# A fused attention and Fourier layer: the head as a pipeline with one slot per token tile, and a mixed order of output tiles in the last head pair

### What is the reference?

```python
# x: (8, 4096, 1024) float32; 16 heads of 64
xn = _layernorm(x, axis=-1)
q = (xn @ Wq.T + bq)   # -> heads; k and v in the same way
scores = einsum('bhqd,bhkd->bhqk', q, k) / 8
attn = softmax(scores)
out = einsum('bhqk,bhkd->bhqd', attn, v)   # -> (8, 4096, 1024)
attention = out @ Wo.T + bo
x_freq = fft(xn, axis=-1)
y = real(ifft(einsum('bnd,do->bno', x_freq, w_freq), axis=-1)) + bias
result = x + attention + y
```

### What does the change do?

The head's plan has 32 entries, one for a token tile, in place of 8 entries for four tiles: of block b the four entries hold the K job (and Q 0), the first V job, the second V job, and nothing (or Q 1). TensorE runs a loop over slots: in slot t it does the transposes of tile t, on even slots the value products of one step, then the jobs of entry t-4, then the scores of unit t-5. The normalisation of odd tiles moves to ScalarE, as an Identity activation with scale rstd and bias -mean*rstd; that bias comes from one small VectorE operation per odd tile. The Ln and Exp that make rstd handle two tiles at a time. The evacuation of the first pair's K jobs moves from VectorE to ScalarE, with a semaphore of its own. The x tiles have 7 buffers for 6, the normalised tiles 2 for 4. In the plan of the last pair, after every second O2 job stands one of the jobs left in `back` (O1), where before eight O2 jobs stood together.

```diff
@@ -81,17 +83,24 @@
     def _end(self, j):
         if self.jobs[j][0] != "Z":
             self.fil_ord[j] = len(self.fil_ord)
-        self.con_ord[j] = len(self.con_ord)
+        if self.jobs[j][0] == "K" and self.jobs[j][1] == 0:
+            self.key_ord[j] = len(self.key_ord)
+        else:
+            self.con_ord[j] = len(self.con_ord)
 
     def _build(self):
         for b in range(8):
-            here = []
-            for kind in ([("K", 0, b)] + ([("Q", b)] if b < 2 else [])
-                         + [("V", 0, 2 * b), ("V", 0, 2 * b + 1)]):
-                j = self._begin(kind)
-                self._end(j)
-                here.append(j)
-            self.head.append(here)
+            here = [[("K", 0, b)], [("V", 0, 2 * b)], [("V", 0, 2 * b + 1)], []]
+            if b == 0:
+                here[0].append(("Q", 0))
+            if b == 1:
+                here[3].append(("Q", 1))
+            for kinds in here:
+                self.head.append([])
+                for kind in kinds:
+                    j = self._begin(kind)
+                    self._end(j)
+                    self.head[-1].append(j)
         todo = []
         dft = []
         for cp in range(2):
@@ -150,7 +159,12 @@
                 if p < 6 or (p == 6 and qs >= 2):
                     first.append(("K", p + 1, qs))
             if p == 7 and qs >= 1 and d == 4:
-                back = [("O2", 8 * (qs - 1) + i) for i in range(8)] + back
+                mixed = []
+                for i in range(8):
+                    mixed.append(("O2", 8 * (qs - 1) + i))
+                    if i % 2 and back:
+                        mixed.append(back.pop(0))
+                back = mixed + back
             if s >= NST - 1:
                 credit = min(credit + SLOTS_A_STEP, CREDIT_MAX)
                 time = min(time + CHORE_A_STEP, 1.5)
...
@@ -296,9 +311,9 @@
     xh16 = XH.bitcast(F16)
     EO = [xh16[:, i * 512:(i + 1) * 512] for i in range(2)]
     UB = xh16[:, 1024:3072]
-    x_a = SL[:, 2 * 4096:5 * 4096].bitcast(F32)
-    XT = [x_a[:, i * 1024:(i + 1) * 1024] for i in range(6)]
-    XN = [SL[:, 5 * 4096 + i * 1024:5 * 4096 + (i + 1) * 1024] for i in range(4)]
+    x_a = SL[:, 2 * 4096:5 * 4096 + 2048].bitcast(F32)
+    XT = [x_a[:, i * 1024:(i + 1) * 1024] for i in range(NXT)]
+    XN = [SL[:, 5 * 4096 + 2048 + i * 1024:5 * 4096 + 3072 + i * 1024] for i in range(2)]
 
     def ub(c, a):
         return UB[:, ((a % 2) * 2 + c) * 512:((a % 2) * 2 + c + 1) * 512]
...
@@ -354,6 +372,18 @@
 
         blk = stack.enter_context(nc.Block())
 
+        def wait_normed(eng, t):
+            if t % 2:
+                eng.wait_ge(s_xo, t // 2 + 1)
+            else:
+                eng.wait_ge(s_xn, t // 2 + 1)
+
+        def wait_consumed(eng, j):
+            if j in plan.key_ord:
+                eng.wait_ge(s_key, plan.key_ord[j] + 1)
+            else:
+                eng.wait_ge(s_con2, plan.con_ord[j] + 1)
+
         def adds_at(s):
 
             g, d = divmod(s, NST)
...
@@ -509,26 +539,24 @@
                     sums(plan.z_at[s])
 
             te.wait_ge(s_id, 16)
-            for t in range(4):
-                transposes(t)
-            te.wait_ge(s_con, 3 * 16)
-            te.wait_ge(s_bz, 2 * 16)
-            for b in range(8):
-                te.wait_ge(s_xt, 4 * b + 4)
-                for j in plan.head[b]:
-                    for i in range(plan.n_slots(jobs[j])):
-                        filler(j, i)
-                if b == 0:
-                    scores(0)
-                    scores(1)
-                else:
-                    step(2 * b - 1)
-                if b < 7:
-                    transposes(4 * b + 4)
-                step(2 * b)
-                if b < 7:
-                    for t in range(4 * b + 5, 4 * b + 8):
-                        transposes(t)
+            for t in range(NTT + 5):
+                if t < NTT:
+                    transposes(t)
+                if t == 4:
+                    te.wait_ge(s_con, 3 * 16)
+                    te.wait_ge(s_bz, 2 * 16)
+                if t >= 8 and t % 2 == 0:
+                    te.wait_ge(s_ex, t - 6)
+                    values(t - 8)
+                    values(t - 7)
+                if 4 <= t < NTT + 4:
+                    if t % 4 == 0:
+                        te.wait_ge(s_xt, t)
+                    for j in plan.head[t - 4]:
+                        for i in range(plan.n_slots(jobs[j])):
+                            filler(j, i)
+                if t >= 5:
+                    scores(t - 5)
             for s in range(15, NSTEP):
                 step(s)
             now, at = plan.open_at_end
@@ -547,14 +575,31 @@
 
             def rstd(t):
                 c = t % 8
-                sc.wait_ge(s_st, 3 * (t + 1))
-                sc.activation(LNV[:, c:c + 1], MV[:, 2 * c + 1:2 * c + 2], AF.Ln,
+                sc.wait_ge(s_st, 3 * (t + 2))
+                sc.activation(LNV[:, c:c + 2], MV[:, 2 * c + 1:2 * c + 4:2], AF.Ln,
                               bias=EPSB).then_inc(s_rs, 1)
-                sc.wait_ge(s_rs, 2 * t + 1)
+                sc.wait_ge(s_rs, t + 1)
                 if t >= 8:
-                    sc.wait_ge(s_xn, t - 7)
-                sc.activation(RSTD[:, c:c + 1], LNV[:, c:c + 1], AF.Exp,
+                    wait_normed(sc, t - 8)
+                    wait_normed(sc, t - 7)
+                sc.activation(RSTD[:, c:c + 2], LNV[:, c:c + 2], AF.Exp,
                               scale=-0.5).then_inc(s_rs, 1)
+
+            def normed(t):
+                c = t % 8
+                sc.wait_ge(s_nm, t // 2 + 1)
+                if t >= 2:
+                    sc.wait_ge(s_tp, t - 1)
+                sc.activation(XN[t % 2], XT[t % NXT], AF.Identity, bias=NMR[:, c:c + 1],
+                              scale=RSTD[:, c:c + 1]).then_inc(s_xo, 1)
+
+            def first_keys(b):
+                j = plan.where[("K", 0, b)]
+                if b == 0:
+                    sc.wait_ge(s_con, 3 * 16)
+                sc.wait_ge(s_fil, plan.fil_ord[j] + 1)
+                sc.activation(kbuf(0)[:, b * 512:(b + 1) * 512], pf[plan.bank[j]], AF.Identity,
+                              bias=BQK[:, 8:9]).then_inc(s_key, 1)
 
             def exps(u):
                 s = u // 2
@@ -567,20 +612,20 @@
 
             sc.wait_ge(s_ms, 2)
             rstd(0)
-            rstd(1)
-            for t in range(NTT):
-                if t + 2 < NTT:
+            for t in range(NTT + 4):
+                if t >= 5 and t % 4 == 1:
+                    first_keys(t // 4 - 1)
+                if t % 2 == 0 and t < NTT:
+                    normed(t + 1)
+                if t < NTT:
+                    sc.wait_ge(s_tp, t + 1)
+                    sc.activation(XNT.rearrange("p (j t) -> p j t", j=8)[:, :, t * 128:(t + 1) * 128],
+                                  ptr.rearrange("p (j t) -> p j t", j=8),
+                                  AF.Copy).then_inc(s_xt, 1)
+                if t >= 6:
+                    exps(t - 6)
+                if t % 2 == 0 and t + 2 < NTT:
                     rstd(t + 2)
-                sc.wait_ge(s_tp, t + 1)
-                sc.activation(XNT.rearrange("p (j t) -> p j t", j=8)[:, :, t * 128:(t + 1) * 128],
-                              ptr.rearrange("p (j t) -> p j t", j=8),
-                              AF.Copy).then_inc(s_xt, 1)
-                if t % 4 == 3:
-                    exps(t - 3)
-                    exps(t - 2)
-                elif t % 4 == 0 and t >= 4:
-                    exps(t - 2)
-                    exps(t - 1)
             for u in range(30, 2 * NSTEP):
                 exps(u)
...
@@ -711,35 +756,40 @@
 
             def normed(t):
                 c = t % 8
-                v.wait_ge(s_rs, 2 * t + 2)
-                if t >= 4:
-                    v.wait_ge(s_tp, t - 3)
-                v.tensor_scalar(XN[t % 4], XT[t % 6], MV[:, 2 * c:2 * c + 1], RSTD[:, c:c + 1],
+                v.wait_ge(s_rs, t + 2)
+                if t >= 2:
+                    v.wait_ge(s_tp, t - 1)
+                v.tensor_scalar(XN[t % 2], XT[t % NXT], MV[:, 2 * c:2 * c + 1], RSTD[:, c:c + 1],
                                 ALU.subtract, ALU.mult).then_inc(s_xn, 1)
 
-            def first_jobs(b):
-                if b == 0:
+            def neg_mean_rstd(t):
+                c = t % 8
+                v.wait_ge(s_rs, t + 1)
+                if t >= 8:
+                    wait_normed(v, t - 8)
+                v.scalar_tensor_tensor(NMR[:, c:c + 1], MV[:, 2 * c:2 * c + 1], -1.0,
+                                       RSTD[:, c:c + 1], ALU.mult, ALU.mult).then_inc(s_nm, 1)
+
+            for t in range(2):
+                stats(t)
+            normed(0)
+            neg_mean_rstd(1)
+            stats(2)
+            for t in range(NTT + 5):
+                if t % 2 and t + 1 < NTT:
+                    normed(t + 1)
+                    neg_mean_rstd(t + 2)
+                if t == 5:
```

(58 more changed lines are left out.)

### What did one profiled run look like?

One profiled execution on the slowest core, in us unless ns is written; L12 is line 12 of the kernel. 1 busy time (PEld: TensorE's weight loads), 2 busy tenths in 40 slices (PEclk: granted clock), 3 DMA queues, 4 the chain that ended last, 5 costly groups with the idle time before them and its releaser, 6 DMA issues.

```text
span 2164.3 us, 39840 instructions; the slowest of 8 cores (2154.6 to 2164.3 us)
## 1 busy us (share of the span) xinstructions
PE 2034.1 (94%) x12096; PEld 632.5 (29%) x12096; DVE 1702.6 (79%) x1898; ACT 1972.7 (91%) x2145; POOL 34.1 (2%) x67
## 2 busy tenths in 40 slices
PE   3778998999999999999999999999999999999997
PEld 2343222223333222333222222222333222222221
DVE  5666998998777777777777777777777787788887
ACT  3447998999999999999999999999999999998995
POOL 0000000000000000000000000000000000000000
PEclk9779999999999999999999999999999999999999
DMA  7223301220002111100121111211001222355566
GB/s 176 96 73 74 50 1 24 47 52 1 1 1 43 50 50 49 40 2 1 42 59 60 49 50 50 69 49 40 6 1 24 77 68 79 108 165 171 172 187 213
DMA packets 70572, 138.99 MB, mean 64 GB/s; under 512 B 8288, under 2 KB 9312, under 8 KB 70240
## 3 DMA queue, kind: packets, MB, share of 16 engines
q1 hardware_dynamic: 60048, 119.04, 17.4%
q0 software_dynamic: 9744, 17.31, 5.3%
q10 hardware_dynamic: 576, 0.09, 0.0%
HBM read 103.38 MB, written 50.33 MB: 71 GB/s over the span
## 4 chain that ended last, share of the span: by engine, by line
PE 85%; ACT 6%; issue 4%; DVE 3%; DMA 2%; ACTq 0%; SPq 0%; DVEq 0%; POOL 0%; POOLq 0%
PE pS L459 27%; PE pO L476 23%; PE pF L386 6%; PE pF L409 6%; PE pF L400 6%; PE pF L393 6%; PE pF L441 6%; ACT pbuf L565 4%; PE pF L421 1%; DMA slots<-x 1%; ACT xnt L575 1%; DVE psum_p L710 1%; PE pF L488 1%; PE pF L413 1%; PE pO L371 1%
## 5 line engine op out<-in xcount | busy, mean ns | idle before, releaser
L565 ACT ACTIVATE pbuf<-pS 128x1024 f16<-128x1024 f32 x2048 | 1928.0, 1028 | 135.1 <-PE pS L461 129.9
L710 DVE TENSOR_TENSOR psum_p<-psum_p,pbuf 128x2048 f16<-128x2048 f16 x896 | 1096.6, 1224 | 233.6 <-ACT pbuf L565 207.5
L459 PE MATMUL pS<-qbuf,kbuf 64*128 64x512 f16 x1920 | 740.8, 387 | 19.5 <-ACT pbuf L565 19.4
L461 PE MATMUL pS<-qbuf,kbuf 64*128 64x512 f16 x1920 | 741.8, 387 | 0.0
L476 PE MATMUL pO<-pbuf,slots 128*64 128x512 f16 x2048 | 634.8, 392 | 0.1
L478 PE MATMUL pO<-pbuf,slots 128*64 128x512 f16 x2048 | 634.9, 392 | 0.0
L459 PEld LDWEIGHTS pS<-qbuf,kbuf 64*128 64x128 f16 x1920 | 176.8, 92 | 770.3 <-issue 769.2
L476 PEld LDWEIGHTS pO<-pbuf,slots 128*64 128x64 f16 x2048 | 140.7, 108 | 234.0 <-issue 234.0
L461 PEld LDWEIGHTS pS<-qbuf,kbuf 64*128 64x128 f16 x1920 | 176.8, 92 | 0.0
L386 PE MATMUL pF<-xnt,wkb 128*128 128x512 f16 x512 | 160.5, 413 | 12.4 <-ACT xnt L575 11.1
L441 PE MATMUL pF<-xnt,slots 128*128 128x512 f16 x512 | 149.8, 382 | 17.2 <-DVE xh L633 10.1
(11 more groups left out here) (62 smaller groups left out, 942.5 us busy)
## 6 DMA issues: line engine op xcount, KB each, us to landing
part_scr<-xh SPq DMA_DIRECT2D x128, 256.0 KB, 2.1
xh<-part_scr SPq DMA_DIRECT2D x128, 256.0 KB, 3.5
slots<-x SPq DMA_DIRECT2D x32, 512.0 KB, 4.3
xh<-x SPq DMA_DIRECT2D x64, 256.0 KB, 3.0
out<-xh SPq DMA_DIRECT2D x64, 256.0 KB, 4.3
wkb<-wk POOLq DMA_DIRECT2D x8, 256.0 KB, 6.8
wqb<-wq POOLq DMA_DIRECT2D x8, 256.0 KB, 7.2
wvb<-wv POOLq DMA_DIRECT2D x4, 512.0 KB, 6.9
```

What stands on the lines that cost most here:

```text
L459: te.matmul(b[:, 0:512], k[0:64, kc * 128:(kc + 1) * 128], q[0:64, :], start=True, stop=True)
L461: te.matmul(b[:, 512:1024], k[64:128, kc * 128:(kc + 1) * 128], q[64:128, :], start=True, stop=True, tile_position=(64, 0)).then_inc(s_sc, 1)
L565: sc.activation(pbuf(s)[:, (u % 2) * 1024:(u % 2 + 1) * 1024], ps[u % 2], AF.Exp, bias=-LN64, scale=0.125).then_inc(s_ex, 1)
L710: v.tensor_tensor(psb(g), psb(g), pbuf(s), ALU.add).then_inc(s_add, 1)
```

### What were the times without the change?

| | before |
|---|---|
| three executions | 2176.91 to 2381.61 us, median 2381.18 us |
| the profiled execution: its time | 2165.97 us |
| its span (slowest core) | 2164.3 us |
| PE busy | 2034.1 us (94%) |
| ACT busy | 1972.7 us (91%) |
| DVE busy | 1702.6 us (79%) |
| PE, ACT, DVE busy tenths in the first four slices (54 us each) | PE 3 7 7 8, ACT 3 4 4 7, DVE 5 6 6 6 |
| DMA mean over the span | 64 GB/s |

### What did the forecast say?

After the head TensorE was taken as the bound; in the head, waits. Gains of 42 us (head) and about 6 us (last pair) gave 48 us: 2118 us from the profiled execution, 2129 from the lowest time, taken as 2124, range 2100 to 2152.

### Did it help?

The changed kernel is faster. The two profiled executions are closer together: 2165.97 us before, 2118.6 us after, 47.4 us or 2.2%. The timed executions of before lay 11 us above its profiled one; no run here says why, so where the time went is read from the profiles.

The account below looks back on a forecast made before the run.

Parts of the forecast that it names:

- The sum: Whole kernel: 42 us gained in the head plus about 6 us in the last pair, 48 us together.
- the head's pace of 3.7 us a tile: Head: each of three engines has 2.9 us of work a tile; with waits, 3.7 us was estimated.
- the gain from spreading the O2 jobs: Last head pair: spreading the O2 jobs should give back about 6 us.
- What the head gives up is kept to the end: After the head: TensorE bounds the kernel, busy 498.80 of 500 us, so the head's gain stays.
- The head, 42 us: Head: a slot for each tile lets chains run beside the jobs; it ends at 145 us instead of 187.
- The head's start: Start of the head: the first 27 us are bound by loads (DMA share 0.88) and stay.
- ScalarE's normalisation "of some 1.0 us": Head: ScalarE gets 16 normalisations of some 1.0 us each, within about 92 us of work.
- The way to the other side: Head: TensorE's clock stays at 1.2 GHz, head ends at about 212 us, kernel near 2190 us; slower by over 2%: 0.03.

### Why was the prediction right or wrong?

The main cause of the measured gain is the head. With the head of the change alone and the last pair left as it was, the kernel took 2109.7 us beside 2164.7 us before on the same chip (ratio 0.9748). In the profiles of the full change the reciprocal of the first of the 64 groups, which marks the head's end, comes 56.4 us sooner (132.4 for 188.8 us, medians of the cores), and the following 1724 us are the same in both kernels.

**The time.** Forecast were 2124 us with a range of 2100 to 2152, counted from the profiled execution and the lowest time of before. Measured were 2119 us, inside that range. The sum said 48 us, and the profiled executions differ by 47.4 us. But that is luck, two errors that cancel: the head brought 56 and not 42 us, and the last pair lost 9 us and did not gain 6. Two steps failed, the head's pace of 3.7 us a tile and the gain from spreading the O2 jobs, and they are taken up below.

**What the head gives up is kept to the end: right.** From the first group to group 56 it is 1724.0 us before and 1724.7 us after.

**The head, 42 us: the mechanism was right, the pace was mis-sized.** The prediction worked out 2.9 us of work a tile for each of the three engines and then, by estimate, put 3.7 us "with waits". The K jobs of the changed kernel, one for four tiles, stand 11.6 us apart, so the pace is 2.9 us a tile. From 42 to 112 us ScalarE, the busiest, works 65.5 of 70 us, which is 2.7 us of work a tile: waits add 0.2 us and not 0.8. The slot does most of its work on tiles that other engines finished earlier (the jobs are four tiles behind the transposes, the scores five), so little is left to wait for. The head's start, which was held to be bound by loads, stayed: the first K job starts at 29.9 us, and before at 31.3 us. A second error in the same step hid part of the first. The forecast let the head end 31.5 tiles after 28 us, which at 2.9 us a tile would be 119 us, an estimate, where the first group came at 132.4 us. From the first to the last K job, 28 tiles, it took 84.0 us for 140.1 before, and that is the whole gain. The 20.1 us behind the last K job are no shorter than the 19.1 us of before, and the forecast had no such term; 8.5 us of them are a load of Fourier weights, for which VectorE waits before it comes to the reciprocal (7.6 us before).

**What of it is which part.** Two parts of the head were taken by themselves, the clock and the division of the normalisation. A block of four tiles took 19.5 us before. A part of that is the clock: the blocks make TensorE wait among the transposes in front of each K job (for the copy of the tile before, up to 2.7 us at a time), and the job then runs at 3.57 us for eight matmuls, 0.45 us each; with discarded matmuls put into those waits, and nothing else changed, the clock of the head rose from 0.81 to 1.00, all K jobs but the first took 1.89 us, and the first group came 18.7 us sooner (the kernel took 2147.0 for 2164.7 us). These are the two levels of 1.2 and 2.4 GHz. The Trainium skill says in "TensorE: Matmul & The Clock Gate", section "What's actually happening", that a gate lets half or all of the clock's pulses through, by how busy the array has been lately; the granted clock here, 0.81 with the waits and 1.00 with them filled, agrees. The slots need no filling: their clock is 0.99 from 3 to 123 us, and between 40 and 113 us the transposes' wait for the copies is 3.8 us, 0.9 us at most. With the slots and every tile on VectorE, the gain is 47.0 of the 56.4 us. That the clock's 18.7 us lie within them is argued, not shown: both remove waits ahead of the same K jobs. The 47.0 us also hold what came with the slots and was not run alone: the K evacuations on ScalarE, the other numbers of buffers, and one Ln and Exp for two tiles. The division between the engines brings the other 9.4 us, and only in the slots, where VectorE would be the pace (busy 59.3 of 64 us with all tiles on it); a part of that is a clock of 0.90 at the end of the head with all tiles on VectorE. Put into the old blocks alone, ScalarE's normalisation made the kernel slower, 2174.6 for 2166.3 us. There it stands ahead of the copies that free the single `ptr`, and TensorE's wait for them grew from 30.8 to 42.6 us; VectorE's waits for the rstd that ScalarE makes grew as well, so the cause is read from the trace and not isolated.

**ScalarE's normalisation "of some 1.0 us": a small miss.** It took 1.24 us, though the copy of the same 128x1024, from PSUM and in f16, took 1.02 us. Against the forecast's 1.0 us that is 16 x 0.24 = 3.8 us more for the engine that sets the pace. The Trainium skill, "ScalarE: Activation LUTs", section "What ACT_TABLE_LOAD costs", states that each bias or scale read from a 128x1 tile adds about 93 ns to an activation. Two of them would make 0.19 us, an estimate from that figure; the trace shows 0.22 us between the two operations, whose input differs as well.

**The way to the other side, a clock that stays at 1.2 GHz through the head and a time near 2190 us: fell.** The clock was 0.99 over the head (3 to 123 us). The low clock of the old head went with its waits: with these filled by discarded matmuls it was 1.00.

**The last pair, a gain of 6 us: wrong in sign.** The step that failed is "Spreading the O2 jobs should give back about 6 us": it took TensorE's wait of 10 us for the output additions as the sign of too many O2 jobs (two matmuls each, then an addition to the output row on VectorE) in a row. The mixed order alone made the kernel slower, 2173.9 for 2164.7 us, by a ratio of 1.0044: from group 56 to group 63 it took 238.6 us in place of 232.7, the tail 2.4 us more, and TensorE waited 15.0 us for output additions in place of 10.1, and 5.6 us for the evacuation of Q jobs in place of 2.3. What it waits for is a bank: with two filler banks, a job starts once the job two before it has been taken out of PSUM, and an O2 job of two matmuls between them gives VectorE little time for that. And VectorE, which works in order, does the step's addition of exponentials (1.22 us) first. With that evacuation put ahead of the addition in the last pair, and the order still mixed, the stretch fell from 239.0 to 217.7 us, TensorE's wait from 15.1 to 5.4 us, ScalarE's wait for scores from 25.5 to 6.5 us, and the kernel took 2098.2 us. So for the mixed order the position of the evacuation behind the addition is shown as the limit of the last pair. Why the mixture waits oftener than eight O2 jobs together (23 for 17 times) is only argued. In the mixture a short job stands next to a long one or to a Q job four times a group, while the O2 jobs together may fall into a rhythm with the additions. Eight O2 jobs together with the evacuation first were not run.

**The tail.** It grew from 15.7 to 18.4 us. The plan leaves ten jobs behind the last step (ten O2) where it left nine (one O1, two of its matmuls already done, and eight O2); that this is the cause is not shown.

**What stays open:** the ratio of the full change is 0.9736, while its two parts, timed beside other executions of the kernel before, multiply to 0.9748 x 1.0044 = 0.979, which is also what the profiled executions give (2118.6 / 2165.97 = 0.978). The executions of before that were timed beside the full change are 11 us longer than its profiled one, and that 0.5% has no cause in these runs.

### What carries over to other kernels?

Where several engines hand tiles to each other, cut the work into slots in which an engine mostly serves tiles that the others have finished. The pace then comes near the busiest engine's work per tile, here 2.9 us for 2.7 us of work, against the 4.9 us of blocks. Only in the slots did moving a normalisation to another engine pay (9.4 us); in the blocks the same move cost 9.7 us. What follows the pipeline does not shrink with it: here the 20 us behind the last K job stayed.

Before reordering jobs because an engine waits for their evacuation, look at what stands ahead of the evacuation in the other engine's queue: here putting the evacuation first brought 21 us, and reordering the jobs lost 9 us.

### What was not expected of the hardware?

Matmuls whose result is thrown away shortened a kernel bound by waits: 98 of them, 24.6 us of TensorE's busy time, took the head's first group from 188.8 to 170.1 us, because the granted clock was then 1.00 and not 0.81 when the real jobs came.

All eight cores held a granted clock of 1.00 with TensorE busy 498 of 500 us.
